# Projecting gates and values in the kernel stage and loading them in the mixer

### What does this kernel compute?

```python
def _mixer(x, w_in, conv_w, w_bc, D_skip, w_out):
    proj = x @ w_in                                   # x: 16 images, 840 padded tokens, 192 wide
    gate, vraw, params = jnp.split(proj, [D_INNER, 2 * D_INNER], axis=-1)     # D_INNER = 384
    v = silu(causal_conv(vraw, conv_w))               # 4 taps: needs 3 tokens to the left
    bc = (v @ w_bc).reshape(Bsz, T, N_HEADS, 2, D_STATE)
    Bm, Cm = _l2norm(bc[..., 0, :]), _l2norm(bc[..., 1, :])
    ...
    y = scan(Bm, Cm, A, dt, S, v)                     # A, dt, S come from params alone
    gated = (y + D_skip * u) * silu(gate)
    return gated.reshape(Bsz, T, D_INNER) @ w_out
```

### Which lines change?

Gates and values of all blocks are computed in `step_kernels`, one gate block in each of the first 112 steps and one third of a group of four blocks' values in three of every four of them. ScalarE evicts both and issues their stores to `gate_rows` and `v_t` in HBM. The values' operands change sides: 480 token columns (`xts`) now stream against one 128-column weight. The mixer no longer projects them; it loads a block's 123 value columns (the halo with them) and its gates. The mixer's constants are loaded in the kernel stage. Semaphores of a stage are cleared and used again two stages later.

```diff
@@ step_kernels
+        gate = sb("gate", [L, 4, DI])
+        value = sb("value", [128, 3, GW])
+        b_gate = [sp.ps(ctx, f"kn_gate{i}", [128, 512]) for i in range(2)]
+        b_value = [sp.ps(ctx, f"kn_value{i}", [128, 512]) for i in range(2)]
...
             def _(eng):
+                def gates(n):
+                    eng.wait_ge(s_gmm, n + 1)
+                    if n >= 4:
+                        eng.wait_ge(s_gstore[n % 4], 16 * (n // 4))
+                    eng.activation(gate[:, n % 4, :], b_gate[n % 2][0:L, 0:DI], ACT.Silu).then_inc(s_gate, 1)
...
+                def values(n):
+                    g, f = n // 3, n % 3
+                    eng.wait_ge(s_vmm, n + 1)
+                    if g:
+                        eng.wait_ge(s_vstore[f], 16 * g)
+                    eng.activation(value[:, f, :], b_value[n % 2][:, 0:GW], ACT.Copy).then_inc(s_value, 1)
...
                 for t in range(L):
                     g = t // TG
+                    at = 3 * (t // GT4) + t % GT4
+                    if t < NT:
+                        if t % GT4 < 3:
+                            values(at)
+                        gates(t)
+                    if 0 < t <= NT:
+                        store_gates(t - 1)
+                    if t < NT and t % GT4 < 3:
+                        store_values(at)
                     eng.wait_ge(s_turned, t + 1)
...
             @block.vector
             def _(eng):
+                eng.wait_ge(s_const, loaded)
+                for k in range(2):
+                    eng.tensor_scalar(wg[:, k, :], wg[:, k, :], n1[:, k:k + 1], None, ALU.mult).then_inc(s_w, 1)
...
+                def gates(n):
+                    g, j = n // GT4, n % GT4
+                    if j == 0:
+                        eng.wait_ge(s_xt[g % 2], 16 * (g // 2) + 16)
+                    if n >= 2:
+                        eng.wait_ge(s_gate, n - 1)
+                    for kk in range(2):
+                        mm = eng.matmul(b_gate[n % 2][0:L, 0:DI], xts[:, g % 2, kk, L * j:L * j + L], wg[:, kk, 0:DI],
+                                        start=(kk == 0), stop=(kk == 1))
+                    mm.then_inc(s_gmm, 1)
+
+                def values(n):
+                    g, f = n // 3, n % 3
...
+                    for kk in range(2):
+                        mm = eng.matmul(b_value[n % 2][:, 0:GW], wg[:, kk, DI + 128 * f:DI + 128 * f + 128], xts[:, g % 2, kk, :],
+                                        start=(kk == 0), stop=(kk == 1))
+                    mm.then_inc(s_vmm, 1)
+
+                eng.wait_ge(s_w, 2)
                 for t in range(L):
+                    if t < NT:
+                        if t % GT4 < 3:
+                            values(3 * (t // GT4) + t % GT4)
+                        gates(t)
                     eng.wait_ge(s_step, 3 * t + 3)
                     heads_turned(t, lambda h: ring[:, t % RING, 1, h, 2:KW])
@@ mixer
-                def load_xt(ci, b, p, i):
-                    k = ci * B + b
-                    eng.wait_ge(e["gmm"], done(k - 2))
-                    src = xtv[:, :, bass.ds(b, 1), bass.ds(ci * L, L)].rearrange("p k o t -> p k (o t)")
-                    eng.dma_start(xts[:, p, :, :], src).then_inc(s_xt[p], 16)
+                def load_v(ci, b, p, i):
...
+                    eng.wait_ge(e["conv"], done(k - 2))
+                    if isinstance(ci, int) and ci == 0:
+                        dst, at = vb[:, p, :, 3:3 + L], bass.ds(b * CH * L, L)
+                    else:
+                        dst, at = vb[:, p, :, :], bass.ds((b * CH + ci) * L - 3, L + 3)
+                    eng.dma_start(dst, vt_all[:, :, at]).then_inc(s_v[p], 16)
+
+                def load_gates(ci, b, p, i):
+                    k = ci * B + b
+                    eng.wait_ge(e["gy"], done(k - 2))
+                    eng.dma_start(sg[:, p, :], tile(gate_rows, ci, b)).then_inc(s_gate[p], 16)
...
-                mixer_turns(eng, in_order((2, step), (2, norms), (2, weighted), (2, skipped), (0, halos)))
+                mixer_turns(eng, in_order((2, step), (2, norms), (2, weighted), (2, skipped)))
...
-                mixer_turns(eng, in_order((2, squares), (2, inputs), (1, silu), (2, masked), (2, unit_c), (0, values),
-                                          (3, gated), (0, gates), (4, store)))
+                mixer_turns(eng, in_order((2, squares), (2, inputs), (1, silu), (2, masked), (2, unit_c),
+                                          (3, gated), (4, store)))
...
-                mixer_turns(eng, in_order((2, states_in), (4, project), (3, scores), (0, values), (3, scan), (2, turned), (0, gates),
+                mixer_turns(eng, in_order((2, states_in), (4, project), (3, scores), (3, scan), (2, turned),
                                           (3, gated)))
```

More of the change, by code:

```diff
@@ L139, in phase, with clear_spent @@
     def phase(self):
+        self.clear, self.spent, self.used = self.clear + self.spent, self.used, []
         return ExitStack()
+    def clear_spent(self, eng):
+        for s in self.spent:
+            eng.sem_clear(s)
     def sb(self, ctx, name, shape, dt=F32):
@@ L146, in ps, with stage_sem @@
         return ctx.enter_context(self.nc.psum_tensor(name, shape, dt))
+    def stage_sem(self, name):
+        s = self.clear.pop(0) if self.clear else self.sem(name)
+        self.used.append(s)
+        return s
     def sem(self, name):
@@ L184, in tokenizer @@
         acc = sp.ps(ctx, "tk_acc", [128, 2, 512])
[L185 to L189, removed]
+        s_const, loaded, s_zero, s_zout = sp.const, sp.constants(10), sp.stage_sem("tk_zero"), sp.stage_sem("tk_zeroed")
+        s_in = [sp.stage_sem("tk_in0"), sp.stage_sem("tk_in1")]
+        s_mm, s_ev, s_posb = sp.stage_sem("tk_mm"), sp.stage_sem("tk_ev"), sp.stage_sem("tk_posb_ready")
+        s_st = [sp.stage_sem("tk_st0"), sp.stage_sem("tk_st1")]
+        s_cls, s_misc = sp.stage_sem("tk_cls"), sp.stage_sem("tk_misc")
         hb = h_rows.rearrange("(b t) d -> b t d", b=B)
@@ L304, in normalise @@
         pp = sp.ps(ctx, "nm_pp", [128, 2, 512])
[L305 to L313, removed]
+        s_const, loaded, s_w = sp.const, sp.constants(4), sp.stage_sem("nm_w")
+        s_in = [sp.stage_sem("nm_in0"), sp.stage_sem("nm_in1")]
+        s_mv, s_sc, s_x, s_xr = sp.stage_sem("nm_mv"), sp.stage_sem("nm_sc"), sp.stage_sem("nm_x"), sp.stage_sem("nm_xr")
+        s_tp, s_xt, s_pp, s_pt = sp.stage_sem("nm_tp"), sp.stage_sem("nm_xt"), sp.stage_sem("nm_pp"), sp.stage_sem("nm_pt")
+        s_sx = [sp.stage_sem("nm_stored_x0"), sp.stage_sem("nm_stored_x1")]
+        s_sxt = [sp.stage_sem("nm_stored_xt0"), sp.stage_sem("nm_stored_xt1")]
+        s_sp = [sp.stage_sem("nm_stored_params0"), sp.stage_sem("nm_stored_params1")]
+        s_link, s_glink = sp.stage_sem("nm_link"), sp.stage_sem("nm_glink")
+        s_hb, s_shb = sp.stage_sem("nm_hb"), [sp.stage_sem("nm_stored_hb0"), sp.stage_sem("nm_stored_hb1")]
         with nc.Block() as block:
@@ L335, in _ @@
                     eng.wait_ge(s_shb[p], AHEAD + 16 * (NG // 2))
+                sp.clear_spent(eng)
             @block.vector
@@ L463, in __init__, with step_kernels @@
         self.kern = sp.sb(ctx, "st_kern", [L, 2, L, SEQ])
-def step_kernels(nc, sp, c, params, kern_rows, steps):
+        self.ident = sp.sb(ctx, "st_ident", [128, 128])
+        self.wg = sp.sb(ctx, "st_wg", [K2, 2, 2 * DI])
+        self.n1 = sp.sb(ctx, "st_n1", [K2, 2])
+        self.wbc = sp.sb(ctx, "st_wbc", [128, 3, EP])
+        self.wout = sp.sb(ctx, "st_wout", [128, 3, D])
+        self.cw = sp.sb(ctx, "st_cw", [128, 3, 4])
+        self.dskip = sp.sb(ctx, "st_dskip", [L, H])
+        self.block_mask = sp.sb(ctx, "st_block_mask", [EP, DI])
+        self.step_mask = sp.sb(ctx, "st_step_mask", [EP, EP])
+        self.head_col = sp.sb(ctx, "st_head_col", [H * NS, H])
+def step_kernels(nc, sp, c, params, xt, kern_rows, gate_rows, vt, steps):
     with sp.phase() as ctx:
@@ L476, in sem @@
         def sem(name):
-            return sp.sem("kn_" + name)
+            return sp.stage_sem("kn_" + name)
         RING = 4
@@ L481, in step_kernels @@
         NGRP = L // TG
-        ident = sb("ident", [128, 128])
+        ident, wg, n1 = steps.ident, steps.wg, steps.n1
+        xts = sb("xts", [K2, 2, 2, GW])
+        gate = sb("gate", [L, 4, DI])
+        value = sb("value", [128, 3, GW])
         a_raw = sb("a", [CB, H, L])
@@ L499, in step_kernels @@
         acc = [sp.ps(ctx, f"kn_acc{i}", [128, 1024]) for i in range(2)]
-        s_const, loaded, s_par, s_mem = sp.const, sp.constants(1), sem("par"), sem("mem")
+        b_gate = [sp.ps(ctx, f"kn_gate{i}", [128, 512]) for i in range(2)]
+        b_value = [sp.ps(ctx, f"kn_value{i}", [128, 512]) for i in range(2)]
+        s_const, loaded, s_par, s_mem = sp.const, sp.constants(10), sem("par"), sem("mem")
+        s_w, s_gmm, s_gate = sem("w"), sem("gates_mm"), sem("gates")
+        s_xt = [sem("xt0"), sem("xt1")]
```

(112 more changed lines are left out.)

28 lines of the change are left out of this document (9 added, 19 removed).

### What does the profiler show before the change?

One profiled execution on the slowest core, in us unless ns is written; L12 is line 12 of the kernel. 1 busy time (PEld: TensorE's weight loads), 2 busy tenths in 40 slices (PEclk: granted clock), 3 DMA queues, 4 the chain that ended last, 5 costly groups with the idle time before them and its releaser, 6 DMA issues. The chain is left out here.

```text
span 3736.2 us, 66425 instructions
## 1 busy us (share of the span) xinstructions
PE 3183.4 (85%) x17514; PEld 2637.4 (71%) x17514; DVE 2101.5 (56%) x6013; ACT 1156.9 (31%) x3109; POOL 1791.9 (48%) x2303
## 2 busy tenths in 40 slices
PE   8965546438999999999996999999469999999997
PEld 8962215326777777777774888888358888888886
DVE  1125558975777777777774377766634344434432
ACT  0002224223333333333342444444112222222222
POOL 0015524444555555555553166666655455545544
PEclk9985656558999999999998999999679999999999
DMA  6545527433232323223212132332243444344432
GB/s 215 198 159 174 173 80 192 124 98 78 75 85 69 90 69 90 69 79 80 69 45 67 33 97 80 86 91 71 71 92 69 74 77 76 63 72 77 68 62 33
DMA packets 341694, 342.50 MB, mean 92 GB/s; under 512 B 84927, under 2 KB 308768, under 8 KB 340536
## 3 DMA queue, kind: packets, MB, share of 16 engines
q1 hardware_dynamic: 225335, 205.74, 21.4%
q0 software_dynamic: 51200, 57.00, 9.2%
q10 hardware_dynamic: 65057, 78.65, 6.2%
HBM read 159.51 MB, written 178.01 MB: 90 GB/s over the span
## 5 line engine op out<-in xcount | busy, mean ns | idle before, releaser
L1727 POOL DMA_INDIRECT out_rows<-ex_ans,ex_to x256 | 397.0, 1551 | 427.9 <-ACT ex_ans L1755 327.3
L1781 DVE TENSOR_TENSOR ex_ht<-ex_sil,ex_bank 128x512 f32<-128x512 f32 x256 | 175.7, 687 | 318.7 <-ACT ex_sil L1747 318.7
L1831 PE MATMUL ex_bank<-ex_w,ex_ht 128*128 128x192 f32 x2048 | 343.0, 326 | 0.0
L1831 PEld LDWEIGHTS ex_bank<-ex_w,ex_ht 128*128 128x128 f32 x2048 | 336.0, 190 | 4.9
L1747 ACT ACTIVATE ex_sil<-ex_bank 128x512 f32<-128x512 f32 x256 | 153.3, 599 | 501.9 <-PE ex_bank L1820 498.5
L971 DVE SCALAR_TENSOR_TENSOR mx_cv<-mx_vb,mx_cw,mx_cv 128x120 f32<-128x120 f32 x1008 | 294.1, 345 | 0.0
L1301 POOL DMA_INDIRECT slots<-ff_z,ff_sidx x224 | 227.7, 1016 | 134.8 <-issue 69.0
L622 PE MATMUL kn_acc<-kn_ident,kn_ring 112*120 112x112 f32 x726 | 147.1, 373 | 168.6 <-DVE kn_ring L604 150.3
L848 POOL TENSOR_TENSOR mx_rn<-mx_rs,mx_half 120x12 f32<-120x12 f32 x112 | 257.8, 2302 | 21.1 <-POOL mx_rs L845 21.1
L622 PEld LDWEIGHTS kn_acc<-kn_ident,kn_ring 112*120 112x120 f32 x726 | 113.7, 200 | 203.3 <-DVE kn_ring L604 141.9
L915 ACT ACTIVATE mx_vt<-mx_cv 128x360 f32<-128x360 f32 x112 | 56.3, 503 | 568.1 <-DVE mx_cv L971 568.1
(11 more groups left out here) (236 smaller groups left out, 7475.8 us busy)
## 6 DMA issues: line engine op xcount, KB each, us to landing
kern_rows<-st_kern SPq DMA_DIRECT2D x15, 2160.0 KB, 13.2
st_kern<-kern_rows SPq DMA_DIRECT2D x72, 450.0 KB, 4.0
slots<-tk_zeros ACTq DMA_DIRECT2D x8, 3136.0 KB, 11.3
ex_z<-slots SPq DMA_DIRECT2D x64, 392.0 KB, 3.6
nm_h<-h_rows SPq DMA_DIRECT2D x28, 360.0 KB, 4.2
x_rows<-nm_x ACTq DMA_DIRECT2D x28, 360.0 KB, 4.5
hb_rows<-nm_hb SPq DMA_DIRECT2D x28, 360.0 KB, 6.0
x_t<-nm_xts ACTq DMA_DIRECT2D x28, 360.0 KB, 6.8
```

The lines of the kernel that those rows point to most:

```text
L1727: eng.indirect_dma_start(out=out[:, :], out_offset=IndirectOffsetOnAxis(ap=to[:, p, j:j + 1], axis=0), in_=ans[:, p, j, :], in_offset=None ...
L1831: ins = eng.matmul(o, ht[:, p, f, 128 * j:128 * j + 128], w2[:, px, f, :], start=(f == 0), stop=(f == NH - 1))
```

### How long did it take before?

| What | Value |
|---|---|
| Time, median of three | 3730.03 us |
| The profiled execution's own time | 3737.88 us |
| Its span | 3736.2 us |
| TensorE, VectorE, ScalarE, GpSimd busy over the span | 85%, 56%, 31%, 48% |
| Kernel stage, 650 to 825 us | TensorE 81.35 us busy, VectorE 160.64, ScalarE 43.18; clock 0.50; 60 steps (360 transposes) |
| Mixer, 1200 to 1400 us | TensorE 191.86 us busy, VectorE 144.60, ScalarE 80.00, GpSimd 106.93; clock 1.00 |
| First mixer matmul | 850.31 us |

### What was expected?

The prediction took waits to bound the mixer and TensorE's in-order work to bound the changed kernel stage. +150 us there and -18 in the mixer gave +132, 3862 us; likeliest 3875 with the clock risk, range 3825 to 3985 us.

### Did it help?

Run time went up by 3.9%.

The changed kernel takes 3880.39 us, the median of four runs (3869.27 to 3881.69), against 3732.49 us for the kernel before on the same chips: a ratio of 1.039, 95% interval 1.0365 to 1.0414. It is 148 us slower, 5 us above the likeliest time of the prediction (3875 us) and inside its range.

A forecast was written before the change was run, and what follows sets the result against it.

The forecast's parts named there:

- the mechanism that was forecast: Kernel stage: TensorE's in-order projections and transposes replace VectorE as pace, 423 against 277 us, so it grows some 146 us.
- a slot is a loop of waits: Mixer: projections fill TensorE's waits in a 10.25 us slot; removing 2.95 us saves 0 to 0.2 a slot, 10 in all.
- TensorE's work as the limit: Mixer: TensorE's work sets the slot, 2.95 us come off in full, 330 us, time about 3550 us; chance of faster 0.12.
- The step's price: Kernel stage, TensorE per step: gates 1.46, values 1.37 on average, transposes 0.76, together 3.6 us; 403 us for 112 steps.
- Its 423 us: Kernel stage's loop after the change: 403 us for 112 steps and about 20 for the last eight, against 277 us.
- the last eight: Kernel stage: the last eight steps, after the 112 with projections, were put at about 20 us.
- the sum of the terms: Whole program: +150 us for the kernel stage and -18 us for the mixer give +132 us, 3862 us.
- Constants no longer loaded at the mixer's start: Start of the mixer: 8 us saved because constants are no longer loaded there.
- A few more: Start of the kernel stage: a few us more for the weights, on top of some 146 us.
- The clock risk: Mixer: with TensorE only about 67% busy the clock may fall; a tenth less mean clock would cost about 80 us.

### Why was the prediction right, and which terms were off?

**The main cause.** The change moves the projections from a stage where they cost nothing into one where they cost time. The kernel stage's 120 steps, from the first to the last start of VectorE's first operation, grew from 269.3 to 410.4 us: 141.1 of the 144 us between the two profiled spans. They grew because TensorE has to do about 3.09 us of projections and transposes in order in each of 112 steps, where VectorE alone had set a pace of 2.2 us on average (269.3 over 120). With the stores of gates and values left out the steps still took 367.9 us, 98.6 more than before, and TensorE was busy for 280 of 280 us in the middle of them. This is the mechanism that was forecast.

**The second cause is ScalarE's issuing,** which the forecast did not have. With all products and all bytes kept, and only the stores issued by SyncE in place of ScalarE, the steps fell by 38.9 us, to 371.5, and the program from 3880.39 to 3845.49 us. While ScalarE stands at a store (single issues of 2.58 and 2.35 us near 707 us), the copy that frees TensorE's PSUM waits, then TensorE, then VectorE's ring. From the first to the last transposes TensorE was idle for 38.4 us with ScalarE issuing and 18.0 with SyncE, and for the same products it was busy for 381.06 and 362.43 us, at a mean granted clock of 0.92 and 0.96: about half of the cost is waiting, half is the lower clock beside it. The stores also changed DMA queue in that run, but with the products left out neither issuer nor queue made a difference (the steps took 347.9 and 346.8 us). The Trainium skill, page "DMA: Bandwidth & Descriptors", section "Issuing engines are not separate DMA queues", says that all issuers share the same 16 engines, so that another issuer saves only sequencer time, usually small beside the transfer. The 347.9 and 346.8 us agree with the first half. The second half holds here at the median, 0.336 us for a gate store's issue against 3.9 us to its landing, but not for the long issues (up to 3.38 us), and ScalarE's sequencer time was what counted.

**The transfers are a limit just below.** Without the products the steps took 347.9 us with the DMA engines 89% busy, and 286.9 us without the stores as well. So had TensorE been freed in some other way, the stage would by this have stayed about 79 us longer than before.

**The mixer: right, with its reason.** The forecast was that a slot is a loop of waits (B/C product, scores, VectorE's product, scan, ScalarE's copies) and that the projections fill gaps in it, so that removing them brings 10 us in all. The slot read 10.25 us before and 10.09 after, and the mixer 1145.1 and 1142.5 us. With the projections taken out of the old mixer for 96 of 112 blocks, and no loads added, the program was 0.4% slower, where TensorE's work as the limit would have made it 283 us faster (96 x 2.95). In that run's profile a slot at full clock took 10.16 us. TensorE was busy for 191.86 of 200 us in the mixer before, and yet its work was not the limit: when it left, the wait for ScalarE's copy grew from 0.39 to 1.63 us and one of 0.98 us for VectorE's product appeared.

**The step's price: too high.** The forecast added single durations to 3.6 us a step. Measured from start to start it is 3.49 us with values and 1.88 without, 3.09 on average, because TensorE starts one group before the record of the last has ended: 1.79, 1.45 and 0.74 us of records fit into 3.49. The sum was 403 us for the 112 steps where TensorE needs 346.

**A term was missing: the stores.** The forecast had no term for 41 MB of stores or their issue. Its 423 us counted from the first to the last transposes (277 before). There the changed kernel took 418.9 us, and 376.5 with the stores left out:

```profile
L716 PE MATMUL kn_acc<-st_ident,kn_ring x726: 257/259/446, 556.7 to 975.6; 112*120 112x112 f32 x182
```

```profile
L720 PE MATMUL kn_acc<-st_ident,kn_ring x726: 257/259/444, 556.4 to 932.9; 112*120 112x112 f32 x182
```

So TensorE's part of the sum was too high by 46.5 us (57 in the 112 steps, about 10 too low for the last eight and the ends), and the missing stores were worth 42.4. That the two cancelled is luck; the stage's total was closer than its parts. The program's total has luck in it too: the sum of the terms gave 3862 us, 18 too few, and the likeliest time of 3875 us came from adding a margin for a fall of the clock in the mixer that did not happen.

**The small terms.** Constants no longer loaded at the mixer's start: 8 us forecast. From the last step to the mixer's first B/C product it took 7.9 us less, but in that stretch the first projections are gone and the loads of values are new as well, so the constants' own share is not shown. "A few more" at the stage's start: 8.3 us measured. The mixer itself gained 2.6 us where 10 were forecast. VectorE's preparation in the kernel stage now begins behind a wait for all ten constants, the last of them needed only by the mixer. The row of the changed kernel's timeline:

```profile
525.63 1.15 DVE L656 TENSOR_SCALAR st_wg<-st_wg,st_n 96x768 f32<-96x768 f32 x2 [19.69 <-DMA st_dskip<-in_d_skip]
```

**The clock risk did not come true.** The forecast feared a lower clock in a mixer where TensorE is only 67% busy. The windows of the changed kernel:

```profile
1200.00:1400.00 200.00, 148.18 (x846) 106.19 (x845) 137.89 (x412) 69.84 (x240) 99.74 (x158) 1.00 0.39 111
1400.00:1600.00 200.00, 148.49 (x839) 105.64 (x837) 138.22 (x411) 66.85 (x229) 101.69 (x159) 0.99 0.37 105
```

TensorE is 74% busy, with gaps of up to 1.7 us, at a clock of 0.99 to 1.00 (2.4 GHz). In the kernel stage the clock even rose, from 0.50 between 650 and 825 us to 0.95 between 620 and 900, and the products were done at nearly full speed. The fear was not empty, though: with the projections merely left out of the mixer before, the mean clock of the whole program was 0.901 in a run of 3735.86 us and 0.890 in one of 3778.71.

**What stays open.** With neither products nor stores the steps took 286.9 us, 17.6 more than before. VectorE's two waits behind late input loads are 15.5 us of these; whether ScalarE's extra copies are the rest was not tried. In the changed kernel no engine waits for an input load. Issuer and DMA queue of the stores were only changed together. Why the clock held in one mixer with gaps and not in the other was not found. The 4.9 us in the later stages lie within the spread of the runs.

### What carries over to other kernels?

An engine at 96% in a software pipeline may be filling waits; before moving its work away, follow one period from a product back to itself, and see whether the work lies in it or beside it. Price a stage that takes in work by the engine's start-to-start distance in its own order, and give every new store a term twice, for the transfer and for the engine that issues it. When an engine both frees a buffer that others wait for and issues stores, let another engine issue them: here that alone gave back 35 of the 148 us.

### What did the runs show of the hardware?

- A store's issue on ScalarE took 0.336 us at the median for gates and up to 3.38 us (values: 0.648, up to 3.17) in a stage with 221 GB/s of transfers; issued by SyncE under 250 GB/s the gates' had a median of 0.781 and a maximum of 3.72 us, at no cost to the steps. The forecast had counted issues as free.
- With the old mixer's projections left out, the mean clock of the whole program was 0.882 to 0.901 in ten runs (0.900 to 0.906 for the kernel before beside it), and seven of them were spread over 43 us. The changed kernel's mixer, with as many gaps, had a clock of 0.95 to 1.00 between 1050 and 2000 us.
- Records of TensorE's groups overlap: 3.98 us of them (1.79, 1.45 and 0.74) in a step of 3.49 us. A mixer slot of 10.25 us at 96% busy was still at 74% after 2.95 us of products, 29% of the slot, had gone.
